# A graph-attention network in one program: the last two blocks of a layer as one sequence, and filler products ahead of it

## The edit

1. Blocks S and T of each layer are written out as one sequence on PE, ACT and DVE (`layer_end`). T's expansion, scoring and score turn move into R. T has a row buffer and PSUM banks of its own.
2. `keep_busy` issues products of the identity with itself that nobody reads: in R, 24 (layer 0) or 12 (layers 1 and 2) ahead of the turn of S's scores, and in layer 0 eight more ahead of the turn of its weights.
3. DVE's loads of the pair bases into registers are issued a block earlier, ahead of the score.
4. The last row block of layers 0 and 1 is stored with 128 rows instead of 53; the last block's residual load and output store are cut into 48 and 5 rows.
5. Before layer 0, the indices are made earlier, the source turn comes ahead of the last x scores, the loads of x change places, and the last piece of the first table is stored from ACT's queue.

```diff
--- before.py
+++ after.py
...
+def node_parts(i):
+
+    n = nodes(i)
+    return ((0, n),) if n % 16 == 0 else ((0, n - n % 16), (n - n % 16, n))
...
-    feats = [dram(f"feats{l.number}", (N, l.ROW)) for l in DENSE]
+    feats = [dram(f"feats{l.number}", (NP if l.number else N, l.ROW)) for l in DENSE]
...
+    rowt = sb([NODES, 262])
...
-                "x_turned5", "x_scores3", "x_turned6", "x_scores4", "src_turned", "base_row", "locals_turned", "flags_summed",
+                "x_turned5", "x_scores3", "x_turned6", "src_turned", "x_scores4", "base_row", "locals_turned", "flags_summed",
-    DVE_STEPS = ("rows_cast", "consts_made", "x_vectors", "firsts", "bases_made", "local_rows", "flags_made", "src_cast", "mask_rows", "factor_rows",
-                 "indices_made", "base_row_kept", "path_known", "tables_made")
+    DVE_STEPS = ("rows_cast", "consts_made", "x_vectors", "firsts", "bases_made", "local_rows", "src_cast", "flags_made", "indices_made", "mask_rows", "factor_rows",
+                 "base_row_kept", "path_known", "tables_made")
...
+    def row_buffer(B):
+
+        return rowt if B % BLKS == BLKS - 1 else rowb[B % 2]
+
+    def heads_bank(B):
+
+        return ps[3] if B % BLKS == BLKS - 1 else ps[5]
+
+    def expansion_bank(B):
+
+        return ps[5] if B % BLKS == BLKS - 1 else ps[4]
+
+    def row_bank(B):
+
+        return ps[4] if B % BLKS == BLKS - 1 else ps[6]
...
-                sp.dma_start(feats[l.number + 1][i * NODES:i * NODES + nodes(i), :], rowb[B % 2][0:nodes(i), 0:nxt.ROW]).then_inc(lsem(f"row_stored{B % 2}"), 16)
+                sp.dma_start(feats[l.number + 1][i * NODES:(i + 1) * NODES, :], row_buffer(B)[:, 0:nxt.ROW]).then_inc(lsem(f"row_stored{B % 2}"), 16)
             else:
                 sp.wait_ge(lsem("normalized"), i + 1)
-                sp.dma_start(out[i * NODES:i * NODES + nodes(i), :], yb[i % 2][0:nodes(i), :]).then_inc(lsem(f"out{i % 2}"), 16)
+                for r0, r1 in node_parts(i):
+                    sp.dma_start(out[i * NODES + r0:i * NODES + r1, :], yb[i % 2][r0:r1, :]).then_inc(lsem(f"out{i % 2}"), 16)
...
+        act.wait_ge(sem("x_scored"), NCH)
+        act.wait_ge(sem("X_copied"), NCH)
+        own = slice((NCH - 1) * CB, BLKS)
+        act.dma_start(feats[0].rearrange("(p k) c -> p k c", k=BLKS)[XT0:XP, own, :], X[XT0:XP, own, :]).then_inc(sem("feats0_out"), 16)
...
+        def layer_end(S, bases):
+
+            R, T = S - 1, S + 1
+            for p in range(pairs(BLKS - 2)):
+                if p == 5:
+                    exponential(T)
+                evacuate(S, p, bases)
+            elu(R)
+            last = load_bases(T)
+            for p in range(pairs(BLKS - 1)):
+                evacuate(T, p, last)
+            keep_turned(R)
+            deviation(R)
+            keep_scores(R)
+            elu(S)
+            elu(T)
+            keep_turned(S)
+            keep_scores(S)
+            deviation(S)
+            keep_turned(T)
+            keep_scores(T)
+            deviation(T)
...
 def expand(B):
+            if i == BLKS - 1:
+                pe.wait_ge(lsem("combined"), B - 2)
...
 def heads(B):
+            if B and i < BLKS - 1:
                 pe.wait_ge(lsem("combined"), B)
...
+        def keep_busy(count, z):
+            for _ in range(count):
+                nc.tensor.matmul(z[:, 384:384 + P], lhsT=ident, rhs=ident, start=True, stop=True)
+
+        def layer_end(S):
+
+            R, T = S - 1, S + 1
+            for p in range(5):
+                aggregate(S, p)
+            heads(R)
+            aggregate(S, 5)
+            aggregate(S, 6)
+            turn_weights(T)
+            for p in range(7, pairs(BLKS - 2)):
+                aggregate(S, p)
+            for p in range(pairs(BLKS - 1)):
+                aggregate(T, p)
+            turn_row(R)
+            heads(S)
+            score_row(R)
+            heads(T)
+            turn_row(S)
+            score_row(S)
+            turn_row(T)
+            score_row(T)
+
         pe.wait_ge(sem("dve_made"), dve_count("tables_made"))
         for B in range(TOTAL):
             l, i = placed(B)
-            more, prior = i < BLKS - 1, i > 0
+            if i == BLKS - 2:
+                layer_end(B)
+            if i >= BLKS - 2:
+                continue
             if i == 0:
                 for stage_of in (spread_windows, expand, turn_scores, turn_weights):
                     stage_of(B)
-            shift = 2 if i == BLKS - 2 else 0
+            ending = i == BLKS - 3
             for p in range(pairs(i)):
                 if p == 0 and i == 0:
                     spread_windows(B + 1)
                 aggregate(B, p)
-                if p == 8 and i < BLKS - 2:
+                if p == (3 if ending else 8):
                     spread_windows(B + 2)
                     pe.wait_ge(lsem("d_windows"), B + 3)
-                if more:
-                    if p == 1 - shift // 2:
-                        expand(B + 1)
-                    elif p == 3 - shift:
-                        turn_scores(B + 1)
-                    elif p == (4 if shift else 7):
-                        turn_weights(B + 1)
-                if prior:
-                    if p == (2 if not shift else 5):
+                if p == 1:
+                    expand(B + 1)
+                elif p == 3:
+                    if ending:
+                        keep_busy(24 if l.number == 0 else 12, ps[3])
+                    turn_scores(B + 1)
+                elif p == 7:
+                    if ending and l.number == 0:
+                        keep_busy(8, ps[4])
+                    turn_weights(B + 1)
+                elif p == 6 and ending:
+                    expand(B + 2)
+                elif p == 9 and ending:
+                    turn_scores(B + 2)
+                if i:
+                    if p == 2:
                         heads(B - 1)
-                    elif p == (5 if not shift else 7) and more:
+                    elif p == 5:
                         turn_row(B - 1)
-                    elif p == (8 if not shift else 9) and more:
+                    elif p == 8:
                         score_row(B - 1)
...
+        def layer_end(S, bases, last):
+
+            R, T = S - 1, S + 1
+            segment_max(T)
+            add_column(S, 1, bases)
+            add_column(S, 2, bases)
+            normalize(R - 1)
+            alphas(T)
+            add_column(S, 3, bases)
+            weight_windows(T, 0)
+            add_column(S, 4, bases)
+            for g in range(1, groups(BLKS - 1)):
+                weight_windows(T, g)
+            add_column(S, 5, bases)
+            add_column(S, 6, bases)
+            combine(R)
+            for p in range(7, pairs(BLKS - 2)):
+                add_column(S, p, bases)
+            activate(R)
+            for p in range(1, pairs(BLKS - 1)):
+                add_column(T, p, last)
+            normalize(R)
+            combine(S)
+            activate(S)
+            combine(T)
+            normalize(S)
+            activate(T)
+            normalize(T)
...
+            ending = i == BLKS - 3
             for p in range(pairs(i)):
-                if more:
-                    if p == 0 and i == 0:
-                        spread_blocks(B + 1)
-                    elif p == 3 - shift:
-                        score(B + 1)
-                    elif p == 4 - shift:
-                        segment_max(B + 1)
-                    elif p == 5 - shift:
-                        alphas(B + 1)
-                    elif p == (4 if shift else 7):
-                        weight_windows(B + 1, 0)
-                    elif p == (5 if shift else 8):
-                        for g in range(1, groups(i + 1)):
-                            weight_windows(B + 1, g)
+                if p == 0 and i == 0:
+                    spread_blocks(B + 1)
+                elif p == 3:
+                    following = load_bases(B + 1)
+                    if ending:
+                        last = load_bases(B + 2)
+                    score(B + 1)
+                elif p == 4:
+                    segment_max(B + 1)
+                    if ending:
+                        spread_blocks(B + 2)
+                elif p == 5:
+                    alphas(B + 1)
+                elif p == 7:
+                    weight_windows(B + 1, 0)
+                elif p == 8:
+                    for g in range(1, groups(i + 1)):
+                        weight_windows(B + 1, g)
+                elif p == 9 and ending:
+                    score(B + 2)
```

More of the change, by code:

```diff
@@ L1545, in prepare_sp @@
             sp.dma_start(table0[0:XT0, own, :], X[0:XT0, own, :]).then_inc(sem("feats0_out"), 16)
-            if c >= NCH - 2:
-                rest = slice(0, (NCH - 1) * CB) if c == NCH - 2 else own
+            if c == NCH - 2:
+                rest = slice(0, (NCH - 1) * CB)
                 sp.dma_start(table0[XT0:XP, rest, :], X[XT0:XP, rest, :]).then_inc(sem("feats0_out"), 16)
```

(42 more changed lines are left out.)

106 lines of the change are left out of this document (46 added, 60 removed).

## What the kernel has to compute

```python
def _gat(x, src, dst, W, a_src, a_dst, b, concat):
    h = (x @ W).reshape(n, h_, c_)
    e = (h * a_src).sum(-1)[src] + (h * a_dst).sum(-1)[dst]
    e = jnp.where(e > 0, e, 0.2 * e)
    m = jax.ops.segment_max(e, dst, num_segments=n)
    w = jnp.exp(e - m[dst])
    denom = jax.ops.segment_sum(w, dst, num_segments=n)
    alpha = w / (denom[dst] + 1e-16)
    out = jax.ops.segment_sum(h[src] * alpha[:, :, None], dst, num_segments=n)
    out = out.reshape(n, h_ * c_) if concat else out.mean(axis=1)
    return out + b
...
h = jax.nn.elu(_gat(x, src, dst, W1, as1, ad1, b1, True) + x @ s1W + s1b)   # 4 heads x 64
h = jax.nn.elu(_gat(h, src, dst, W2, as2, ad2, b2, True) + h @ s2W + s2b)   # 4 heads x 64
h = jax.nn.elu(_gat(h, src, dst, W3, as3, ad3, b3, False) + h @ s3W + s3b)  # 6 heads x 128
return _layernorm(x + h, axis=-1)
```

## The kernel as it stood

| what | value |
|---|---|
| median of three runs | 1752.99 us |
| the profiled execution | 1753.78 us, its span 1751.9 us |
| busy, PE / DVE / ACT / POOL | 1244.9 / 915.0 / 380.6 / 1219.9 us |
| POOL gathers | 1248, mean 971 ns |
| granted TensorE clock, mean | 0.806 of full |
| POOL busy, 70 to 530 us / 530 to 610 us | 350.29 of 460 us / 33.31 of 80 us |

### One profiled run, no edit

One profiled execution on the slowest core, in us unless ns is written; L12 is line 12 of the kernel. 1 busy time (PEld: TensorE's weight loads), 2 busy tenths in 40 slices (PEclk: granted clock), 3 DMA queues, 4 the chain that ended last, 5 costly groups with the idle time before them and its releaser, 6 DMA issues.

```text
span 1751.9 us, 26650 instructions
## 1 busy us (share of the span) xinstructions
PE 1244.9 (71%) x8446; PEld 1198.3 (68%) x8446; DVE 915.0 (52%) x2593; ACT 380.6 (22%) x1124; POOL 1219.9 (70%) x1271
## 2 busy tenths in 40 slices
PE   7367667666666627777788787863777777778777
PEld 7356666656666527777777777752777777777776
DVE  5555555445555325555555554532666666666664
ACT  2011111111111101222122122110233333333334
POOL 3777777777777177777777777617777777777770
PEclk9986666666666658888888888875888888888888
DMA  5423333333333144444444444414444444444440
GB/s 155 140 69 76 77 76 77 75 76 76 76 77 75 50 113 120 129 128 128 129 130 129 127 130 130 118 45 117 130 133 132 131 132 133 132 133 132 131 120 7
DMA packets 114749, 188.15 MB, mean 107 GB/s; under 512 B 24533, under 2 KB 79651, under 8 KB 114576
## 3 DMA queue, kind: packets, MB, share of 16 engines
q0 software_dynamic: 53504, 139.42, 31.3%
q1 hardware_dynamic: 60282, 45.69, 8.7%
q10 hardware_dynamic: 816, 1.25, 0.3%
HBM read 175.33 MB, written 10.93 MB: 106 GB/s over the span
## 4 chain that ended last, share of the span: by engine, by line
PE 36%; POOL 25%; DVE 14%; DMA 12%; issue 10%; ACT 2%; DVEq 1%; SPq 0%; POOLq 0%; ACTq 0%
POOL mem L1643 25%; PE ps L1916 22%; DMA mem<-feats,mem 11%; PE ps L1879 3%; DVE mem L2190 2%; PE ps L1959 2%; PE ps L1938 2%; PE ps L1896 2%; DVE mem L2183 2%; DVE mem L2185 1%; PE ps L1888 1%; DVE mem L2172 1%; DVE mem L2154 1%; DVE mem L2170 1%; DVE mem L2158 1%
## 5 line engine op out<-in xcount | busy, mean ns | idle before, releaser
L1643 POOL DMA_INDIRECT mem<-feats,mem x1248 | 1212.4, 971 | 485.6 <-issue 327.8
L1916 PE MATMUL ps<-mem 128*128 128x128 f32 x4900 | 806.8, 328 | 2.0 <-DVE mem L2212 0.6
L1916 PEld LDWEIGHTS ps<-mem 128*128 128x128 f32 x4900 | 746.3, 238 | 5.4 <-issue 1.0
L1738 ACT ACTIVATE mem<-ps 128x160 f32 (+4 forms) x735 | 226.1, 308 | 997.6 <-PE ps L1916 976.9
L1896 PE MATMUL ps<-mem 128*80 128x48 f32 (+2 forms) x150 | 38.1, 350 | 404.1 <-DVE mem L2161 404.1
L1896 PEld LDWEIGHTS ps<-mem 128*80 128x80 f32 (+2 forms) x150 | 26.4, 233 | 419.1 <-DVE mem L2161 419.1
L2154 DVE TENSOR_TENSOR mem<-mem,ps 128x80 f32<-128x80 f32 (+6 forms) x99 | 20.4, 226 | 340.4 <-DMA mem<-feats,mem 333.6
L2202 DVE TENSOR_TENSOR mem<-mem,ps 128x420 f32<-128x420 f32 (+1 forms) x294 | 181.2, 660 | 8.3 <-PE ps L1905 7.4
L2212 DVE TENSOR_TENSOR mem<-mem,ps 128x4 f32 (+2 forms) x660 | 110.4, 167 | 115.4 <-ACT mem L1738 81.7
L1938 PEld LDWEIGHTS ps<-mem 128*128 128x128 f32 (+1 forms) x1200 | 152.2, 200 | 4.0
L1938 PE MATMUL ps<-mem 128*128 128x64 f32 (+3 forms) x1200 | 151.1, 282 | 0.0
(11 more groups left out here) (146 smaller groups left out, 987.0 us busy)
## 6 DMA issues: line engine op xcount, KB each, us to landing
mem<-feats,mem POOLq DMA_INDIRECT x1248
mem<-dloc_d SPq DMA_DIRECT2D x300, 52.5 KB
mem<-mask_d SPq DMA_DIRECT2D x48, 140.6 KB
mem<-mask_d SPq DMA_DIRECT2D x24, 210.9 KB
feats<-mem SPq DMA_DIRECT2D x24, 131.0 KB
feats<-mem SPq DMA_DIRECT2D x24, 130.0 KB
mem<-in_x SPq DMA_DIRECT2D x24, 64.0 KB
out<-mem SPq DMA_DIRECT2D x24, 64.0 KB
```

The source lines that it names most:

```text
L1643: pool.indirect_dma_start(out=rows_of(l, B, t, t + 1)[:, 0, :], out_offset=None, in_=feats[l.number], in_offset=bass.IndirectOffsetOnAxis( ...
L1738: nc.scalar.activation(o.rearrange("p (d h) w -> p d h w", h=l.H), i_, ACT.Copy).then_inc(lsem("evacuated"), 1)
L1916: last = nc.tensor.matmul(z[:, d * ZW:(d + 1) * ZW], lhsT=rows_of(l, B, 2 * p + k, 2 * p + k + 1)[:, 0, d * P:(d + 1) * P], rhs=wide_weigh ...
```

## Measured

The edit saved 1.5% of the run time.

The changed kernel takes 1728.37 us (median of four runs, 1727.58 to 1730.2), the kernel before 1754.67 us beside it (four runs, 1752.6 to 1758.88): a ratio of 0.9848, 95% interval 0.9832 to 0.9865. It is faster by about 26 us.

What follows compares the result with a forecast made beforehand. GpSimd's gathers were taken to pace each layer, with gains only where it stands still at layer ends. About 5.5, 7.5 and 5 us for layers 0 to 2 plus 0.5 for the start gave 18 off 1753: 1735 us, range 1724 to 1746.

Steps and rivals of the forecast that it cites:

- Scoring T inside R takes 3 to 4 us off: At a layer's end, T was scored at 575.80 us after a register load; scoring it earlier was to save 3 to 4 us.
- A fuller PE should draw a higher clock: Drains, with T's own banks: 1 to 2 us off in layer 0, about 2 to 4 us more in layers 1 and 2.
- The fillers' cost: Layer ends on PE: 24 products need 6.3 us against 4.76 us idle, 1.5 us late in layer 0; 12 need 3.2 and fit.
- The slower ending that the prediction feared: Every layer: low-clock fillers take twice as long, hold S's scores back 8 us or more; 1758 us, chance of slower 0.04.
- The store: Last row block, twice on the path: 5.08 us with 53 rows, estimated 3 us with 128, 2 us off each.
- The start: Before layer 0: the changed start was to give about 0.5 us.
- Nothing in the change touches the gathers: Inside a layer: 17 gathers of about 0.95 us, 0.3 us between them, make a block's 21.5 us and stay untouched.

## Review

### Why the prediction was right in sum, and which steps missed

The forecast was 1735 us, in a range of 1724 to 1746; measured were 1728.37. The direction and the place were right: inside a layer GpSimd's gathers set the pace, and the gain is made in the drains, the stretches behind each layer's last gather in which GpSimd stands still. The sum came close partly by luck, because terms that were too small met a loss that was not foreseen: 5.5, 7.5 and 5 us were forecast for the three layers and 0.5 for the start (18.5 together, given as 18); the drains shrank by 10.4, 11.7 and 6.1 us and the first gather came 3.1 us earlier, but layer 2's gathers took 7.7 us longer.

**The main cause, which the prediction did not name, is the order of work on PE.** In the kernel before, PE turned T's weights back after S's fifth pair, and since it runs in order, it stood there until DVE's alphas came (2.16, 1.18 and 1.78 us), with S's other pairs and R's head products ready behind it. The written-out sequence puts that work ahead of the turn. With the turn alone put back early, the changed kernel took 1746.18 us instead of 1728.37: 17.8 us, with 16.8 in the three drains (4.3, 5.4 and 7.1 us). The stage from that turn to T's head products, over the three layers, took 46.9 us before, 28.6 after, and 45.8 with the turn put back. The 17.8 us are not the price in the kernel before, though: the new sequence also has ACT take T's exponential two of S's pairs later, and the early turn waited 3.45, 3.52 and 5.03 us. What each of the two places is worth alone was not run. The whole layer end with fillers and moved loads, taken as the difference to a kernel with only the start and the stores changed (1743.28 us), is worth 15 us net. The wait costs twice: over the three drains of the kernel with the early turn PE was idle 10.0 us longer and busy 6.8 us longer. Behind the wait of layer 2 the granted clock was 0.69 of full where the changed kernel has 1.00, and the first of R's head products of layer 1 took 1.91 instead of 1.03 us.

**"Scoring T inside R takes 3 to 4 us off" failed.** In layer 0 T is scored only 2.1 us earlier against the last gather; in layers 1 and 2 its scores are turned 4.5 and 3.8 us earlier, but its weights only 1.1 us earlier and 1.2 us later. The head start was spent on ACT: T's exponential now stands behind S's fifth evacuation and begins 3.2 and 4.6 us after its input is ready. So with the 2.16 us register loads of the last two blocks put back on T's chain, the drains changed by +0.7, 0.0 and -0.1 us. A duration that stands on the chain of waits of one kernel, as the load did, is no saving once another wait stands behind it.

**"A fuller PE should draw a higher clock" was right, and too small** at 1 to 2 us for layer 0 and 2 to 4 for the others together with the banks. Over the three drains the granted clock rose from 0.72, 0.88 and 0.88 to 0.98, 0.98 and 0.92, and PE's busy time fell by 17.6 us, though part of that is work moved ahead of the drain. From the turn of T's weights to the last aggregation, layer 0 went from 10.0 to 5.1 us. What the banks bring alone was not run; what could be read is that T's head products waited 1.06 us for S's combination in layer 0 before and start right behind the product ahead of them after.

**The fillers' cost** was put at 1.5 us in layer 0, since 24 products need longer than PE's 4.76 us of idle time. They did delay S's turn, by 2.0 us, and the twelve of layers 1 and 2 did fit, at 2.94 us. But leaving them out made the kernel 5.2 us slower, 2.6 of it in the drains; the rest lies in gathers ahead of the fillers and is not theirs. The slower ending that the prediction feared, fillers at the low clock, exists in small: in two kernels, with the register loads of blocks 0 to 22 put back and with the 53-row store put back, they began at half the clock, took 7.7 instead of 5.6 us, and drain 0 was 4.2 and, beside 3.2 us of a slower store, 2.6 us longer. It came nowhere near 1758 us.

**The store** was put at 3 us for 128 rows, 2 us saved at each of two places; it is 1.75 us, and with 53 rows put back it was 4.99 and 4.82 us: 3.2 us each, 6.3 in all.

**The start** was put at 0.5 us and gave 3.1: the first gather came at 31.57 instead of 34.68 us. By the two chains of waits the x load that PE's first turn waits for lands at 9.0 instead of 14.4 us; the prediction gave the start a number without looking at that load. A kernel with the start and the stores alone had its first gather at 32.2 us.

**"Nothing in the change touches the gathers" failed.** The register load was moved in every block, not only in the last two. It put DVE's scans beside GpSimd's gathers in layer 2, which take 1.29 us beside the second scan of the segment maximum, with both operands in SBUF, and 0.95 beside an operation that reads PSUM; so layer 2's gathers took 538.8 instead of 531.1 us. With the load of blocks 0 to 22 put back, they took 528.3 us and the kernel 1725.16 us.

### What to carry to other kernels

Ahead of an in-order engine's wait belongs all the work that is ready; look, where a pipeline runs empty, for idle time on the busiest engine with ready work behind it, and count it twice, once as time and once as the clock behind it. A saving on a side chain is worth nothing while a later step of the chain stands behind other work, as T's exponential did on ACT, so follow the chain over every engine that it crosses. And when a move of instructions pays at one place of a loop, make it there only: here the same move in the other blocks cost 3 us of the gain.

### What the runs showed of the hardware that was not expected

- A store of 53 partitions lands in 4.8 to 5.1 us, one of 128 partitions and more than twice the bytes in 1.75 to 1.78 us.
- GpSimd's indirect gathers stretch from 0.95 to between 1.19 and 1.29 us beside a VectorE scan with both operands in SBUF, and not beside an operation that reads PSUM (0.95 us).
- The same 24 identity products took 5.62 us at a granted clock of 1.00 over them, and 7.70 or 7.71 us where it was 0.72 or 0.71. In the 4 us ahead of them the clock had been 0.60 (the changed kernel) in the first case and 0.50 in the other two. Filler sized to an idle span therefore overruns it in some kernels and not in others.
